# The stores of the value tiles move from the queue of ScalarE to the queue of SyncE

## The chip, the core and the metric

The kernel runs on one core of one Trainium2 chip. The metric is the device time of one execution in microseconds (us), the lower the better. Times inside an execution come from the hardware profiler and are counted from the first instruction.

## The reference

One macaron block over 4 x 1024 tokens of width 256: half a feed-forward, then attention with a compressive memory, then half a feed-forward again.

```python
x = x + 0.5 * ffn(layernorm(x), w_gate, w_up, w_down)       # hidden width 1024, silu(gate) * up
x = x + attn(layernorm(x), w_q, w_k, w_v, w_o, gate, memories, memory_norms)
x = x + 0.5 * ffn(layernorm(x), w_gate, w_up, w_down)
# attn: q, k, v = x @ w_q.T, x @ w_k.T, x @ w_v.T
#   local:  16 heads of 16, causal softmax(q k^T / 4) v
#   memory: sigma = elu(q) + 1; per memory m of 4: (sigma @ M_m) / clip(sigma @ norm_m), mixed by a softmax
#   out = (g * memory + (1 - g) * local) @ w_o.T, g = sigmoid(gate)
```

All arithmetic is in float32; the kernel splits operands into a high and a low part and multiplies in three products.

## The kernel before

Tokens are cut into 8 chunks of 512 (CHUNKS = 8, LAST = 7), and each chunk into 4 tiles of 128. The kernel has one hand-written instruction stream for each engine: TensorE (PE), VectorE (DVE), ScalarE (ACT), GpSimd (POOL) and SyncE (SP), which issues most DMAs. Each engine works in the order of its own stream, and semaphores (`Tally`) tie the streams together: a `wait_ge` holds everything behind it on that engine.

**Stage 1, rounds c = 0 to 7.** Round c does the first feed-forward of chunk c in eight steps j = 0 to 7 (gate and up products, silu, high part `hi`, low part `lo`), and then the down products in four tiles. Between the steps it does the attention's projections of the chunk before, k = c - 1: queries at j = 4, keys at j = 5, values at j = 6. Each of the four outputs o = 0 to 3 (two of queries, two of keys) is split into three bfloat16 parts: ACT makes `part_h` and `part_m`, POOL makes `part_l`; the streams on POOL take up `part_lo(k, 2)` and `part_lo(k, 3)` only behind `pool_lo` of step 6. SP stores the parts to DRAM in the fixed order h, m, l of o = 0, 1, 2, 3 (`project_chunk`).

**The value tiles.** PE makes four value tiles t = 0 to 3 in PSUM (`v_bank`). ACT copies each into `va`, which has two buffers (t % 2), and raises `v_free`; the tile is then stored to `v_dram`, 256 KB each. So the copies of tiles 2 and 3 wait for the stores of tiles 0 and 1 to land (`va_out`):

```python
act.wait_ge(va_out[t % 2].sem, va_out[t % 2].after(k * 2 + t // 2 - 1))
```

PE waits for all four copies before it goes on from the projections to the transposes of the next chunk's normed input and to the down products, since these reuse the banks:

```python
if k >= 0:
    pe.wait_ge(v_free.sem, v_free.after(k * CT + CT - 1))
if c < LAST:
    pe_xT(pe, ln_f, c + 1, main_bank[2:4])
```

The transposes also wait for `xn` of the next chunk, which DVE makes (line 478). In ACT's stream tiles 0 and 1 are copied at step 6, tiles 2 and 3 at step 7; between them stand silu of step 7 and `hi` of step 6 (line 585), behind them `hi` of step 7.

**The end of stage 1 (the tail).** The projections of chunk 7 follow the eighth round, amid the last memory products and the first scores. There ACT goes from the value copies to `norms_T`, which copies the memory norms' row `rawT` (line 1043), and a chain on DVE starts from it. After the stores of chunk 7 SP loads the operands of the second head group.

**Stage 2** is the local attention over 4 batches and 4 head groups, and **stage 3** the second feed-forward. The change touches neither.

Of the kernel before, what the change touches and what calls it, by code (L numbers as in the profile page):

```python
# [34 lines left out]
CT = 4  # L35
# [6 lines left out]
GROUPS, GH = 4, 4  # L42
# [207 lines left out]
def build(nc, x, wg, wu, wd, wq, wk, wv, wo, memT, norms, gate, out):  # L250
    ctx = ExitStack()
    with ctx:
        def sem(name):
            return ctx.enter_context(nc.semaphore(name))

        def sb(name, shape, dt=F32, where=ctx):
            return where.enter_context(nc.sbuf_tensor(name, shape, dt))
# [15 lines left out]
        v_dram = nc.dram_tensor("v_groups", [B, GROUPS, P, BT, GH * VW], F32, kind="Internal").ap()  # L273
# [26 lines left out]
        with ExitStack() as att:  # L300
# [15 lines left out]
            va = sb("va", [P, 2, HEADS, VW], F32, att)  # L316
# [106 lines left out]
        v_ready, v_free = Tally(sem("v_ready")), Tally(sem("v_free"))  # L423
        va_out = [Tally(sem(f"va_out{t}"), 1, 16) for t in range(2)]
# [236 lines left out]
        LAST = CHUNKS - 1  # L661
# [9 lines left out]
        def v_bank(k, t):  # L671
            at = tail_bank[t // 2] if k == LAST else main_bank[2 + t // 2]
            return at[:, (t % 2) * D:(t % 2 + 1) * D]
# [30 lines left out]
        def _(sp):  # L704
# [21 lines left out]
            def project_chunk(k):  # L726
                b, cc = k // 2, k % 2
                for o in range(2 * DK):
                    dst = q_parts if o < DK else k_parts
                    for s, done in enumerate((ph_done, pm_done, pl_done)):  # L730
                        sp.wait_ge(done.sem, done.after(k * 4 + o))
                        sp.dma_start(dst[s, (o % DK) * P:(o % DK + 1) * P, b * S + cc * CW:b * S + (cc + 1) * CW],
                                     part[s][:, o % 2, :]).then_inc(part_out[o % 2].sem, 16)

            def load(b, g):

                done = stack_in[g].sem

                def rows_of(parts, s, t0, n):
                    v = parts[s, g * GH * HD:(g + 1) * GH * HD, bass.ds(b * S + t0, n)]  # L740
                    return v.rearrange("(h d) t -> d h t", h=GH)

                for i in range(6):
                    rows = slice(i * HD, (i + 1) * HD)
                    for qc in range(2):
                        sp.dma_start(Q[g][rows, qc, :, :], rows_of(q_parts, Q_ROWS[i], qc * CW, CW)).then_inc(done, 16)
                    sp.dma_start(K[g][rows, :, :], rows_of(k_parts, K_ROWS[i], 0, S)).then_inc(done, 16)
                sp.dma_start(Vg[g][:, :, :], v_dram[b, g, :, :, :]).then_inc(done, 16)

            for k in range(LAST):  # L750
                project_chunk(k)
            for t in part_out + va_out:
                sp.wait_ge(t.sem, t.after(2 * LAST - 1))
            sp.wait_ge(ffn1.d_ready.sem, ffn1.d_ready.after(CHUNKS * CT - 1))
            load(0, 0)
            project_chunk(LAST)
            for t in part_out + va_out:
                sp.wait_ge(t.sem, t.after(2 * CHUNKS - 1))
# [192 lines left out]
        def _(act):  # L951
# [68 lines left out]
            def keys(k):  # L1020
                high(k, 2)
                high(k, 3)
                middle(k, 2)
                middle(k, 3)

            def values(k, ts):
                for t in ts:
                    act.wait_ge(v_ready.sem, v_ready.after(k * CT + t // 2 * 2 + 1))
                    act.wait_ge(va_out[t % 2].sem, va_out[t % 2].after(k * 2 + t // 2 - 1))
                    if k == 0 and t == 0:  # L1030
                        act.wait_ge(va_ones, 1)
                    act.activation(va[:, t % 2, :, 0:HD], v_bank(k, t).rearrange("p (h e) -> p h e", h=HEADS),  # L1032
                                   ACT.Copy).then_inc(v_free.sem, 1)
                for t in ts:
                    act.wait_ge(v_free.sem, v_free.after(k * CT + t))
                    act.dma_start(v_dram[k // 2, :, :, k % 2 * CT + t, :].rearrange("g p e -> p g e"),
                                  va[:, t % 2, :, :].rearrange("p (g h) e -> p g (h e)", g=GROUPS)
                                  ).then_inc(va_out[t % 2].sem, 16)

            def norms_T(k):  # L1040

                act.wait_ge(raw_ready.sem, raw_ready.after(k))
                act.activation(rawT_sb[:, :], raw_bank(k)[0:MEM, :], ACT.Copy,
                               accum_out=sums[:, k % 2:k % 2 + 1]).then_inc(rawT_done.sem, 1)
# [8 lines left out]
            for c in range(CHUNKS):  # L1053
                k = c - 1
                for j in range(FK):
                    act_silu(act, ffn1, c, j)
                    if j:
                        act_hi(act, ffn1, c, j - 1)
                    if c == 0:
                        weights(j)  # L1060
                    if k >= 0:
                        if j == 3:
                            act_xT(act, ln_p, k, xT_bank(k))
                        elif j == 4:
                            queries(k)
                        elif j == 5:
                            keys(k)
                        elif j == 6:
                            values(k, (0, 1))
                        elif j == 7:  # L1070
                            values(k, (2, 3))
                act_hi(act, ffn1, c, FK - 1)
                if c == 0:
                    memories_wo()
                if k >= 0:
                    norms_T(k)
                if c < LAST:
                    act_xT(act, ln_f, c + 1, main_bank[2:4])
                if c == 0:
                    act.activation(gate_e[:, :], gate_sb[:, :], ACT.Exp, scale=-1.0).then_inc(gate_step, 1)  # L1080
                if k >= 0 and k % 2:
                    memory_softmax(k // 2)
            act_xT(act, ln_p, LAST, xT_bank(LAST))
            queries(LAST)
            keys(LAST)
            values(LAST, (0, 1))
            values(LAST, (2, 3))
            norms_T(LAST)
            memory_softmax(B - 1)

# [44 lines left out]
        def _(dve):  # L1135
# [199 lines left out]
            def row_max(b, g, u, n, done):  # L1335

                G = b * GROUPS + g
                qt, h, nh, _, _, slot = UNITS[u]
                s = ring_at[ring_bank(n)][:, :].rearrange("p (h k) -> p h k", h=nh)
                col = qt // CT * MX + h * CT + qt % CT  # L1340
                dve.wait_ge(s_ready.sem, s_ready.after(G * NU + u))
                dve.tensor_reduce(part_mx[:, g % 2, col:col + (nh - 1) * CT + 1:CT, slot], s, AX.X,  # L1342
                                  ALU.max).then_inc(ring_free.sem, 1)
                if u in (NU0 - 1, NU - 1):
                    i = int(u == NU - 1)
                    dve.wait_ge(ring_free.sem, done)
                    if not first(G) and not first(G - 1):
                        dve.wait_ge(mT_ready.sem, mT_ready.after(2 * (G - 2) + i))
                    cols = slice(i * MX, (i + 1) * MX)
                    dve.tensor_reduce(rmx[:, g % 2, cols], part_mx[:, g % 2, cols, :], AX.X,  # L1350
                                      ALU.max).then_inc(mx_done.sem, 1)
# [417 lines left out]
```

## Time and profile before

| | |
|---|---|
| median of 3 runs | 1409.73 us (1406.96 to 1410.4) |
| the profiled execution | 1410.4 us, its span 1408.6 us |
| TensorE busy | 91% of the span |
| VectorE, ScalarE, GpSimd busy | 57%, 43%, 28% |
| mean granted clock of TensorE | 0.958 |

The busy shares are of the whole span; stage 1 ends at about 507 us, the tail at about 604 us. The span leaves out 1.8 us of the execution's time.

### The profile page before, as it was taken

What the parts mean: (1) busy time and instruction counts of PE and PEld (TensorE: products, weight loads), DVE (VectorE), ACT (ScalarE), POOL (GpSimd) and SP (SyncE); (2) the same over time, 40 slices, a digit from 0 to 9 for tenths busy, and PEclk for the clock granted to TensorE, in tenths of its full rate; (3) what the DMA queues carried; (4) which work ended last, traced back from release to release, by engine and by line L of the source; (5) the groups of instructions that cost most, each with busy time, mean ns of one, the idle gap of its engine ahead of it and who ended that gap; (6) DMA issues with size and microseconds to landing.
All of it is one profiled execution on the core that took longest, in us unless ns stands there. A gap on an engine that the chain in (4) does not pass through costs nothing.

```text
span 1408.6 us, 24830 instructions
## 1 busy us (share of the span) xinstructions
PE 1277.0 (91%) x8247; PEld 897.9 (64%) x8296; DVE 800.7 (57%) x1572; ACT 606.4 (43%) x938; POOL 394.9 (28%) x560
## 2 busy tenths in 40 slices
PE   6779797979798887689989998999998899999998
PEld 5768686868677675434434443444443688888887
DVE  5544453544445456868878886888883333333332
ACT  5353432334242412056656665666667422222222
POOL 2242314133222323222222221222222222322232
PEclk9899898999899988889999999999999999999999
DMA  7020202020101156454554654444400111011100
GB/s 269 1 62 18 71 8 68 8 68 24 53 30 46 45 94 118 64 71 69 89 83 67 88 89 70 69 69 69 77 10 24 38 30 28 17 30 30 30 8 22
DMA packets 90213, 78.32 MB, mean 56 GB/s; under 512 B 27904, under 2 KB 79104, under 8 KB 89856
## 3 DMA queue, kind: packets, MB, share of 16 engines
q1 hardware_dynamic: 73216, 68.59, 25.4%
q10 hardware_dynamic: 16896, 8.39, 2.1%
q8 instruction: 62, 1.02, 0.3%
q14 instruction: 39, 0.32, 0.1%
HBM read 47.19 MB, written 29.36 MB: 54 GB/s over the span
## 4 chain that ended last, share of the span: by engine, by line
PE 73%; issue 10%; DVE 5%; ACT 4%; DMA 3%; POOL 2%; SPq 1%; ACTq 0%; POOLq 0%; DVEq 0%
PE big L507 21%; PE bank L531 13%; PE bank L1662 10%; PE bank L1630 9%; PE big L1647 9%; PE bank L507 6%; DVE part_mx L1342 2%; PE bank L488 2%; DMA v_groups<-va 2%; ACT PT L1103 1%; PE bank L1627 1%; DVE X L1280 1%; DMA q_parts<-part_l 1%; POOL gT_l L651 1%; PE bank L1675 1%
## 5 line engine op out<-in xcount | busy, mean ns | idle before, releaser
L1342 DVE TENSOR_REDUCE part_mx<-bank 128x1 f32<-128x512 f32 (+2 forms) x576 | 365.5, 685 | 92.8 <-PE bank L1630 90.9
L1103 ACT ACTIVATE PT<-big 128x1024 f32<-128x1024 f32 (+3 forms) x384 | 298.8, 809 | 239.1 <-PE big L1647 236.2
L1630 PE MATMUL bank<-K,Q 96*128 96x128 bf16 (+2 forms) x1280 | 202.3, 267 | 12.2 <-DVE part_mx L1342 3.8
L1647 PE MATMUL big<-Q,K 99*128 99x512 bf16 (+3 forms) x768 | 190.1, 331 | 21.6 <-issue 17.6
L921 POOL TENSOR_SCALAR_AFFINE_SELECT PT<-PT 128x256 f32<-128x256 f32 x256 | 103.1, 405 | 352.1 <-ACT PT L1103 349.4
L579 ACT ACTIVATE silu<-big 128x512 f32<-128x512 f32 x128 | 76.4, 597 | 289.5 <-PE big L507 280.2
L1630 PEld LDWEIGHTS bank<-K,Q 96*128 96x128 bf16 x1280 | 100.5, 98 | 140.9 <-DVE part_mx L1342 78.8
L1662 PE MATMUL bank<-PT,Vg 128*32 128x512 f32 (+3 forms) x1536 | 166.0, 504 | 1.5 <-ACT PT L1103 1.3
L531 PE MATMUL bank<-wd_h,gT_h 128*128 128x256 f32 x512 | 151.0, 295 | 6.1 <-ACT va L1032 5.7
L651 POOL TENSOR_TENSOR gT_l<-silu,gT_h 128x512 fp32r<-128x512 f32 x64 | 84.6, 1322 | 229.7 <-ACT gT_h L585 229.7
L531 PE MATMUL bank<-wd_l,gT_h 128*128 128x256 f32 x512 | 147.2, 287 | 0.0
L531 PE MATMUL bank<-wd_h,gT_l 128*128 128x256 f32 x512 | 146.7, 287 | 0.0
L651 POOL TENSOR_TENSOR gT_l<-gated,gT_h 128x512 fp32r<-128x512 f32 x64 | 82.8, 1294 | 182.3 <-ACT gT_h L585 182.3
L1647 PEld LDWEIGHTS big<-Q,K 99*128 99x128 bf16 x768 | 67.2, 99 | 89.6 <-ACT PT L1103 38.5
L621 DVE TENSOR_TENSOR gated<-silu,big 128x512 f32<-128x512 f32 x64 | 44.1, 688 | 129.6 <-PE big L507 123.7
L531 PEld LDWEIGHTS bank<-wd_h,gT_h 128*128 128x128 f32 x512 | 102.1, 199 | 8.0 <-ACT va L1032 6.2
L507 PE MATMUL big<-xT_h,wg_h 128*128 128x512 f32 x256 | 101.4, 396 | 1.4 <-DVE xT_l L499 1.4
L531 PEld LDWEIGHTS bank<-wd_l,gT_h 128*128 128x128 f32 x512 | 101.8, 199 | 0.0
L531 PEld LDWEIGHTS bank<-wd_h,gT_l 128*128 128x128 f32 x512 | 101.2, 198 | 0.0
L507 PE MATMUL big<-xT_l,wg_h 128*128 128x512 f32 x256 | 100.6, 393 | 0.0
L507 PE MATMUL big<-xT_h,wg_l 128*128 128x512 f32 x256 | 100.4, 392 | 0.0
L507 PE MATMUL big<-xT_h,wu_h 128*128 128x512 f32 x256 | 99.8, 390 | 0.0
(213 smaller groups left out, 2065.8 us busy)
## 6 DMA issues: line engine op xcount, KB each, us to landing
Q<-q_parts SPq DMA_DIRECT2D x192, 64.0 KB, 5.0
K<-k_parts SPq DMA_DIRECT2D x96, 128.0 KB, 5.6
v_groups<-va ACTq DMA_DIRECT2D x32, 256.0 KB, 2.8
Vg<-v_groups SPq DMA_DIRECT2D x16, 512.0 KB, 8.5
X<-in_x SPq DMA_DIRECT2D x8, 512.0 KB, 8.4
o_groups<-Lg SPq DMA_DIRECT2D x16, 256.0 KB, 2.2
o_in<-o_groups SPq DMA_DIRECT2D x32, 128.0 KB, 2.6
out<-X SPq DMA_DIRECT2D x8, 512.0 KB, 2.9
```

The lines of the kernel that those rows point to most:

```text
L488: last = pe.transpose(at[k][:, t * P:(t + 1) * P], xn[:, t, k * P:(k + 1) * P], ident[:, :])
L507: last = pe.matmul(dst, wi(w[a], k), xi(x_[b], k), start=n == 0, stop=n == 3 * nk - 1)
L531: last = pe.matmul(dst, gT[a][:, j, t * P:(t + 1) * P], wds[b][:, j, :], start=j == 0 and n == 0, stop=j == FK - 1 and n == 2)
L579: act.activation(silu[:, j % 2, :], half(j % 2), ACT.Silu).then_inc(f.silu_done.sem, 1)
L621: dve.tensor_tensor(f.gated[:, j % 2, :], silu[:, j % 2, :], half(2 + j % 2), ALU.mult).then_inc(f.mul_done.sem, 1)
L651: pool.tensor_tensor(gT[1][:, j, :], f.gated[:, j % 2, :], gT[0][:, j, :].bitcast(F32), ALU.subtract).then_inc(f.lo_done.sem, 1)
L921: pool.affine_select(out=diag, in_=diag, compare_op=ALU.is_ge, fill=0.0, base=0, pattern=[[0, 2], [1, P]], channel_multiplier=-1).then_inc ...
L1103: act.activation(PT[:, h0:h0 + 2, 0:w], st[:, :, 0:w], ACT.Exp, scale=SCALE).then_inc(p_done.sem, 1)
L1342: dve.tensor_reduce(part_mx[:, g % 2, col:col + (nh - 1) * CT + 1:CT, slot], s, AX.X, ALU.max).then_inc(ring_free.sem, 1)
L1630: last = pe.matmul(s[:, j * nk * P:(j + 1) * nk * P], Q[g][0:PARTS, qt // CT, h0 + j, qt % CT * P:(qt % CT + 1) * P], K[g][0:PARTS, h0 + j ...
L1647: last = pe.matmul(big[pair][:, j * CW:j * CW + w], K[g][0:ROWS, h, kb * P:(kb + 1) * P], Q[g][0:ROWS, qc, h, CW - w:CW], start=True, stop ...
L1662: last = pe.matmul(bank[2][h * VW:(h + 1) * VW, CW - w:CW], Vg[g][:, kb, h * VW:(h + 1) * VW], PT[:, (i % 2) * GH + h, 0:w], start=i in FI ...
```

## The change

The four stores of a chunk's value tiles leave ACT's stream and go to the end of `project_chunk` in SP's stream, behind the twelve stores of the query and key parts. In the tail the four value tiles are handled by one call in place of two.

```diff
                         sp.dma_start(dst[s, (o % DK) * P:(o % DK + 1) * P, b * S + cc * CW:b * S + (cc + 1) * CW],
                                      part[s][:, o % 2, :]).then_inc(part_out[o % 2].sem, 16)
+                for t in range(CT):
+                    sp.wait_ge(v_free.sem, v_free.after(k * CT + t))
+                    sp.dma_start(v_dram[b, :, :, cc * CT + t, :].rearrange("g p e -> p g e"),
+                                 va[:, t % 2, :, :].rearrange("p (g h) e -> p g (h e)", g=GROUPS)
+                                 ).then_inc(va_out[t % 2].sem, 16)
@@ in act.values
                     act.activation(va[:, t % 2, :, 0:HD], v_bank(k, t).rearrange("p (h e) -> p h e", h=HEADS),
                                    ACT.Copy).then_inc(v_free.sem, 1)
-                for t in ts:
-                    act.wait_ge(v_free.sem, v_free.after(k * CT + t))
-                    act.dma_start(v_dram[k // 2, :, :, k % 2 * CT + t, :].rearrange("g p e -> p g e"),
-                                  va[:, t % 2, :, :].rearrange("p (g h) e -> p g (h e)", g=GROUPS)
-                                  ).then_inc(va_out[t % 2].sem, 16)
@@ the tail on ACT
             keys(LAST)
-            values(LAST, (0, 1))
-            values(LAST, (2, 3))
+            values(LAST, range(CT))
             norms_T(LAST)
```

## Rows read from the trace of the kernel before

**Rows 1.** The page's summary of the chain that ended last, by line.

```profile
PE big L507 21%; PE bank L531 13%; PE bank L1662 10%; PE bank L1630 9%; PE big L1647 9%; PE bank L507 6%; DVE part_mx L1342 2%; PE bank L488 2%; DMA v_groups<-va 2%; ACT PT L1103 1%; PE bank L1627 1%; DVE X L1280 1%; DMA q_parts<-part_l 1%;
```

**Rows 2.** Waits of TensorE, 80 to 508 us: total us, times, longest.

```profile
PE bank L488 <- issue: 47.5, 6, 7.9
PE bank L531 <- ACT va L1032: 5.7, 1, 5.7
```

**Rows 3.** Timeline of TensorE, first instruction behind the wait, rounds 1, 6 and 7.

```profile
105.77 1.94 PE L488 MATMUL bank<-ident,xn 128*128 128x128 f32 x8 [7.94 <-issue]
...
429.06 1.94 PE L488 MATMUL bank<-ident,xn 128*128 128x128 f32 x8 [7.92 <-issue]
...
493.43 0.58 PE L531 MATMUL bank<-wd_h,gT_h 128*128 128x256 f32 x1 [5.70 <-ACT va L1032]
```

**Rows 4.** Timeline of ScalarE in round 6: start, us, what, [idle before].

```profile
422.58 0.94 ACTq L1036 DMA_DIRECT2D v_groups<-va  x2
423.71 0.60 ACT L579 ACTIVATE silu<-big 128x512 f32<-128x512 f32 x1 [0.89 <-POOL gT_l L651]
...
425.02 0.38 ACT L1032 ACTIVATE va<-bank 128x256 f32<-128x256 f32 x1 [0.20 <-DMA v_groups<-va]
425.89 0.38 ACT L1032 ACTIVATE va<-bank 128x256 f32<-128x256 f32 x1 [0.48 <-DMA v_groups<-va]
...
429.59 0.63 ACT L585 ACTIVATE gT_h<-silu 128x512 fp32r<-128x512 f32 x1 [3.31 <-DVE silu L621]
```

**Rows 5.** Timeline of VectorE in round 6, the norm that the transposes need.

```profile
425.02 3.93 DVE L478 TENSOR_SCALAR xn<-X,mv_f,rstd_f 128x256 f32<-128x256 f32 x4 [2.55 <-POOL rstd_f L471]
```

**Rows 6.** Timeline of GpSimd in round 6, low parts of steps 6 and 7.

```profile
424.90 1.26 POOL L651 TENSOR_TENSOR gT_l<-silu,gT_h 128x512 fp32r<-128x512 f32 x1
426.12 2.36 POOL L849 TENSOR_TENSOR part_l<-rest,part_m 128x512 bf16<-128x512 f32 x2
430.29 1.27 POOL L651 TENSOR_TENSOR gT_l<-silu,gT_h 128x512 fp32r<-128x512 f32 x1 [1.81 <-ACT gT_h L585]
```

**Rows 7.** Timeline of SyncE, the last part store of rounds 1 and 6.

```profile
105.42 0.45 SPq L732 DMA_DIRECT2D k_parts<-part_l  x1
...
428.70 0.45 SPq L732 DMA_DIRECT2D k_parts<-part_l  x1
```

**Rows 8.** Waits of SyncE's queue, 424 to 430 us.

```profile
SPq L732 <- POOL part_l L849: 6.6, 1, 6.6
```

**Rows 9.** Time from issue to landing of the value stores (line 1036), all 32.

```profile
DMA to landing us min/median/max: 2.4/2.8/3.7
```

**Rows 10.** The page's DMA issues, last part store: times issued, KB, median us to landing.

```profile
k_parts<-part_l SPq DMA_DIRECT2D x16, 128.0 KB, 2.4
```

**Rows 11.** Timelines of ScalarE and SyncE in round 7.

```profile
492.99 0.38 ACT L1032 ACTIVATE va<-bank 128x256 f32<-128x256 f32 x1 [0.86 <-DMA v_groups<-va]
...
495.70 0.46 SPq L732 DMA_DIRECT2D k_parts<-part_l  x1
```

**Rows 12.** Timelines of ScalarE, VectorE and SyncE in the tail.

```profile
541.38 1.75 ACTq L1036 DMA_DIRECT2D v_groups<-va  x2
545.57 0.38 ACT L1032 ACTIVATE va<-big 128x256 f32<-128x256 f32 x1 [0.61 <-DMA v_groups<-va]
546.58 0.59 ACT L1043 ACTIVATE rawT_sb<-big 4x512 f32<-4x512 f32 x1 [0.63 <-ACT va L1032]
...
547.29 0.15 DVE L1249 TENSOR_TENSOR total<-sums 4x1 f32<-4x1 f32 x1 [1.16 <-ACT rawT_sb L1043]
...
541.48 1.58 SPq L732 DMA_DIRECT2D k_parts<-part_h  x1
```

**Rows 13.** Stretches of rounds 6 and 7: busy us (instructions), granted clock, DMA share, GB/s.

```profile
421.20:429.06 7.86, 0.00 (x1) 0.03 (x1) 4.72 (x6) 3.50 (x9) 6.05 (x6) 0.79 0.58 166
429.06:433.00 3.94, 3.94 (x20) 3.94 (x21) 1.78 (x3) 3.40 (x6) 1.27 (x1) 0.55 0.30 101
...
493.43:497.40 3.97, 3.97 (x18) 3.97 (x19) 0.00 (x0) 1.20 (x3) 2.93 (x3) 0.50 0.87 264
```

## Prediction, made before the change was run

> **What bounds the kernel now.** I read the page's chain first. TensorE holds it: the matmul lines fill most of it, but it also passes through the value stores, 2% of the span, some 27 us [rows 1]. So the moved transfers touch the path, and the question is by how much. Next I asked what TensorE waits for in stage 1, from 80 to 508 us, where the stores lie. There are just two kinds of wait: six of 7.9 us, one in each of rounds 1 to 6, and one of 5.7 us in round 7 [rows 2]. All stand at the same place in the code, behind the step that waits for the four value copies (`v_free`).
>
> The six waits are put down to "issue", so I looked for what came last. In round 6 the last value copy starts at 425.89 and takes 0.38, so `v_free` is complete at 426.27 [rows 4]. VectorE's norm of the next chunk runs from 425.02 to 428.95 [rows 5], and TensorE's transposes start at 429.06 [rows 3], right behind it. So in rounds 1 to 6 the norm ends the wait, and the value copies have 429.06 - 426.27 = 2.8 us to spare. In round 7 there is no next chunk and no norm: TensorE starts at 493.43 [rows 3], 0.06 us behind the last copy (492.99 + 0.38) [rows 11]. There the copies have nothing to spare.
>
> Then I asked where SP is when the tiles are ready, for the change puts the stores behind all its part stores. In round 6 ScalarE issues the first pair from 422.58 on [rows 4]. SP issues its last part store at 428.70 [rows 7], as it waited 6.6 us for GpSimd's low parts [rows 8]. These two low parts run from 426.12 to 428.48, behind the low part of step 6 [rows 6]. They hold SP, and that order doesn't change.
>
> **What is removed.** ScalarE loses its issues, 0.94 us for a pair [rows 4], in 16 pairs, some 15 us. Ahead of step 7's silu this is worth nothing: the silu waits for GpSimd, until 423.71 [rows 4], and the issues would be over at 423.52. Behind the second pair ScalarE is idle 3.3 us until VectorE's product comes [rows 4]. So in rounds 1 to 6 I put the gain at nothing; the cover is GpSimd's low part and VectorE's norm, and if both were gone it could be 0.9 us a round.
>
> **What is added.** SP gets four issues a chunk of about 0.49 us each, the spacing of its part stores; it waits most of the time, so this by itself costs nothing. What counts is when the first pair lands, because `va` has two buffers and copies 2 and 3 wait for it. The steps, in round 6:
>
> - The last part store is issued at 428.70, the first value store 0.49 later, at 429.19.
> - On ScalarE's queue the stretch from the first issue (422.58) to the end of the last copy (426.27) took 3.69 us: two issues, the landing of the pair, the copy. I take the same on SP's queue, plus 0.1 because the three part stores issued just before still move data; they come 0.49 apart at 128 KB each. That gives `v_free` at 432.98.
> - TensorE starts 0.06 later, at 433.04 in place of 429.06: +4.0 us. The 2.8 us to spare are used up: the copies are 6.7 us later.
>
> The distance from SP's last part store to TensorE's start is 0.35 us in round 1 and 0.36 in round 6 [rows 3, 7], and the same in three of the other four; in the fourth it is 0.04 us, which adds 0.3. **Rounds 1 to 6 come to 6 x 4.0 + 0.3 = 24.3 us.**
>
> Round 7 has no slack. The last part store is at 495.70 [rows 11], perhaps 0.3 earlier once ScalarE's issues no longer run beside SP's. So the first value store goes at 495.9 to 496.2, and `v_free` comes at 499.7 to 500.0, against 493.37: **+6.4 us.**
>
> What is late next? Queued behind the two waiting copies on ScalarE are `hi` of step 7, the norms' row and the next chunk's `xT_h`. Before, `hi` ran at 429.59, 0.53 us after TensorE's start, and its low part on GpSimd ended at 431.56, 2.5 us after it [rows 4, 6]. Now `hi` starts about when TensorE does, and the low part ends 1.3 + 0.6 = 1.9 us after the start. The down products ask for it only after the 1.94 us of transposes and 21 matmuls. So it doesn't add to the wait; `xT_h` waits for the transposes as before. Stores 2 and 3 are issued 6.7 us later than before and have the next 40 us. SP's next store is in the next round. Each round thus moves as a block, and nothing of one round's delay is hidden in the next.
>
> **The tail.** Before, ScalarE issues the first pair at 541.38, both issues taking 1.75 us in place of 0.94, and SP's store beside them takes 1.58 [rows 12]. The last copy starts at 545.57, and the norms' row only at 546.58, 0.63 us idle behind the second pair of issues; VectorE had waited 1.16 us for it [rows 12]. Now SP has its last three part stores, 0.49 apart from 541.48 on [rows 12], behind it at about 542.95, so the last copy ends at 542.95 + 3.79 = 546.7, 0.8 later, and the issues that held the norms' row are gone, 0.6 back. **Net +0.2 us.** The loads of the second group start some 0.5 us later, but are wanted only some 25 us later.
>
> **The sum.** 24.3 + 6.4 + 0.2 = 30.9 us. The profiled execution took 1410.4 us (1408.6 of span and 1.8 around it), which gives 1441.3; it is 0.7 above the median of the runs, so against the median it is 1440.6. I take 1441.
>
> **The bounds.** The landing is what the trace doesn't show on this queue. Of 32 value stores the quickest took 2.4 us, the slowest 3.7 [rows 9]; the part store just ahead lands in 2.4 in the median [rows 10]. With 2.4 for the second store the copies end 0.47 + 2.4 + 0.4 = 3.3 us after the first issue, 0.5 a round less than taken; with 3.7 it is 4.6, 0.8 more. Seven rounds and the tail: 30.9 - 4 to 30.9 + 6.4, that is 1436 to 1447. I take the middle since the typical pair, not a single store, was measured in round 6.
>
> **The clock.** TensorE is idle for 7.9 us already, its granted clock is 0.79 of full over that gap, and it restarts at half, 1.2 GHz: 0.55 in the mean over the next 3.94 us in round 6, and 0.50 over 3.97 us in round 7, whose gap was only 5.7 us [rows 13]. The low stretch is there after either gap, so I price the longer one (12 us) at nothing for the clock. The Trainium skill, page "TensorE: Matmul & The Clock Gate", section "Loop structure matters more than you think", says that a long DMA wait ahead of matmuls makes them run at the low clock. The trace agrees, since 0.50 was granted after such a wait. By that rule alone each restart would be charged to the longer wait; by the rows it was paid before.
>
> **Rivals.**
>
> 1. *The move is hidden.* TensorE waited in this place anyway, SP is mostly idle and the traffic is the same. For it: 2.8 us to spare in six rounds. Against it: the copies are 6.7 us later by the order of SP's stream, and the norm's end (428.95) lies ahead of the first issue (429.19). It would give 1410. The Trainium skill, page "DMA: Bandwidth & Descriptors", section "Issuing engines are not separate DMA queues", says that transfers issued by different engines run on the same DMA engines, and that issuing from several only saves the sequencer's time. Of the transfer by itself this would make no change; what stands ahead of the issue is outside it.
>
> 2. *Faster.* ScalarE's freed 0.94 us ahead of silu of step 7 pulls `hi`, GpSimd's parts and VectorE's norm forward, up to 0.9 us in seven rounds: 1410.4 - 6.3 = 1404. It decides only if the pair has landed and been copied by 429.0, which needs the first issue on SP by 425.3; SP is then still waiting for a low part that ends at 427.3. And the silu waits for GpSimd until 423.71, not for the issues.
>
> 3. *Dearer.* The longer gap lengthens the stretch at half clock: another 4 us at 1.2 in place of 2.4 GHz would cost 2 us more in each of seven rounds: 1455. For it: the clock was 0.79 over the present gap, so it had only fallen part of the way through. Against it: gaps of 5.7 and 7.9 us are followed by nearly the same stretch [rows 13].
>
> **How the numbers follow.** The forecast has 0.82, hidden 0.05, faster 0.03, dearer 0.10. The range takes the bounds of the landing and some 2 us at either end for the spread of runs (1406.96 to 1410.4) and part of rival 3: 1433 to 1450. Rounds are told from no change at 0.3%, about 4 us: slower has 0.82 + 0.10 = 0.92, same 0.05, faster 0.03.
>
> **What the profile should show.** TensorE's wait ahead of the transposes at 11.9 us in place of 7.9, and 12.1 in place of 5.7 in round 7; its releaser ScalarE's last value copy. That copy waits for the store some 7 us longer, and ScalarE shows no issues of its own. Value stores on SP directly behind the last low part, landing in 2.4 to 3.3 us. Silu of step 7 unchanged, against silu of step 6. Stages 2 and 3 of the same length. The prediction is wrong if the stores land well above 3.3 us, if the down products wait for GpSimd, or if the low clock lasts longer.

## The result, and the profile after

The changed kernel takes 1441.46 us (median of 4 runs, 1439.72 to 1442.26) against 1408.35 us (1406.48 to 1410.4): a ratio of 1.0233, 95% interval 1.0212 to 1.0253. The forecast was 1441. The profiled execution took 1441.83 us, its span is 1440.1 us, 31.5 above that of the kernel before.

What TensorE waits for in stage 1, 80 to 545 us (total us, times, longest), beside [rows 2]:

```profile
PE bank L488 <- ACT va L1037: 71.8, 6, 12.3
PE bank L531 <- ACT va L1037: 11.9, 1, 11.9
```

The six waits now carry the name of the value copy; before, the norm came last and they were "issue". Together they are 83.7 us against 53.2, which is +30.5 of the span's +31.5.

TensorE behind the wait in rounds 1, 6 and 7, the instructions of [rows 3]:

```profile
110.50 1.97 PE L488 MATMUL bank<-ident,xn 128*128 128x128 f32 x8 [11.89 <-ACT va L1037]
...
452.80 1.97 PE L488 MATMUL bank<-ident,xn 128*128 128x128 f32 x8 [11.88 <-ACT va L1037]
...
523.08 0.58 PE L531 MATMUL bank<-wd_h,gT_h 128*128 128x256 f32 x1 [11.92 <-ACT va L1037]
```

Round 6 on SyncE's queue, beside [rows 7]: the four value stores directly behind the last part store.

```profile
447.12 0.33 SPq L732 DMA_DIRECT2D k_parts<-part_l  x1
447.49 0.43 SPq L732 DMA_DIRECT2D k_parts<-part_h  x1
447.97 0.45 SPq L732 DMA_DIRECT2D k_parts<-part_m  x1
448.46 0.45 SPq L732 DMA_DIRECT2D k_parts<-part_l  x1
448.95 4.18 SPq L736 DMA_DIRECT2D v_groups<-va  x4
```

The same stretch on ScalarE, beside [rows 4]:

```profile
441.95 0.65 ACT L1037 ACTIVATE va<-bank 128x256 f32<-128x256 f32 x2
443.48 0.60 ACT L579 ACTIVATE silu<-big 128x512 f32<-128x512 f32 x1 [0.89 <-POOL gT_l L651]
443.97 0.62 ACT L585 ACTIVATE gT_h<-silu 128x512 fp32r<-128x512 f32 x1
451.49 0.38 ACT L1037 ACTIVATE va<-bank 128x256 f32<-128x256 f32 x1 [6.90 <-DMA v_groups<-va]
452.36 0.38 ACT L1037 ACTIVATE va<-bank 128x256 f32<-128x256 f32 x1 [0.49 <-DMA v_groups<-va]
452.64 0.62 ACT L585 ACTIVATE gT_h<-silu 128x512 fp32r<-128x512 f32 x1
```

Tiles 0 and 1 are ready at 442.60, but their stores go at 448.95 and some 0.5 us later. The third copy sits idle 6.90 us for the first of them; before it was 0.20. The silu still comes 0.89 us behind GpSimd's low part, as in [rows 4]: nothing on ScalarE moved forward by the issues it lost. And `hi` of step 7 starts 0.16 us ahead of TensorE, so it holds nothing.

How long the stores take from issue to landing, all 32, beside [rows 9], and the stretches of [rows 13] now (busy us on the five engines, granted clock, DMA share, GB/s):

```profile
DMA to landing us min/median/max: 2.3/2.4/2.8
```

```profile
440.91:452.80 11.89, 0.01 (x2) 0.01 (x1) 5.21 (x6) 3.62 (x10) 6.04 (x6) 0.71 0.33 99
452.80:456.80 4.00, 4.00 (x22) 4.00 (x23) 1.39 (x2) 3.50 (x6) 1.26 (x1) 0.60 0.47 131
...
523.08:527.05 3.97, 3.97 (x18) 3.97 (x19) 0.00 (x0) 1.03 (x3) 1.28 (x1) 0.50 0.47 132
```

The tail on ScalarE, VectorE and GpSimd, and the last stores on SyncE, beside [rows 12]:

```profile
576.92 0.38 ACT L1037 ACTIVATE va<-big 128x256 f32<-128x256 f32 x1 [0.47 <-DMA v_groups<-va]
577.20 0.57 ACT L1043 ACTIVATE rawT_sb<-big 4x512 f32<-4x512 f32 x1
...
581.51 1.95 DVE L1265 TENSOR_SCALAR wmem<-rexp,rnorm,g_mem 128x4 f32<-128x4 f32 x1
...
579.92 3.51 POOL L902 MEMSET K<- 3x4096 bf16 x1 [7.74 <-DMA v_groups<-va]
...
571.46 1.04 SPq L732 DMA_DIRECT2D k_parts<-part_h  x1
...
573.52 4.18 SPq L736 DMA_DIRECT2D v_groups<-va  x4
```

The tail starts 29.98 us later than before (571.46 against 541.48). In the time of the kernel before, the norms' row thus starts at 547.22 and not 546.58, and the first product weighted by `wmem` (VectorE's `X` operation) at 583.72 - 29.98 = 553.74 and not 552.83: +0.9 us. The small operation on `wmem`, four columns wide, takes 1.95 us and ends at 583.46, when GpSimd's memset of key ones ends (583.43). In the kernel before it takes 1.75 us and the ends lie as close, 552.56 and 552.54. That memset starts when the last value store has landed.

### The profile page after: what moved, and what is told of

It is laid out like the page before. It is cut to its first block, busy times and chain, and to the rows that moved or that the text cites. A ratio compares the mean times of both kernels' runs of the same rounds, so it can differ in the third digit from the quotient of the medians.

```text
span 1440.1 us, 24830 instructions
## 1 busy us (share of the span) xinstructions
PE 1277.1 (89%) x8247; PEld 897.4 (62%) x8296; DVE 801.6 (56%) x1572; ACT 607.0 (42%) x938; POOL 394.8 (27%) x560
## 4 chain that ended last, share of the span: by engine, by line
PE 71%; issue 11%; POOL 5%; DVE 5%; ACT 3%; DMA 2%; SPq 2%; POOLq 0%; DVEq 0%; ACTq 0%
PE big L507 20%; PE bank L531 13%; PE bank L1661 10%; PE bank L1629 9%; PE big L1646 9%; PE bank L507 6%; DVE part_mx L1341 2%; PE bank L488 2%; DMA v_groups<-va 2%; POOL part_l L854 2%; ACT PT L1102 1%; PE bank L1626 1%; DVE X L1279 1%; POOL gT_l L651 1%; SPq L732 1%
## 5 line engine op out<-in xcount | busy, mean ns | idle before, releaser
L488 PE MATMUL bank<-ident,xn 128*128 128x128 f32 x184 | 30.5, 320 | 82.3 <-ACT va L1037 71.8
```

What stands on the lines that cost most here:

```text
L488: last = pe.transpose(at[k][:, t * P:(t + 1) * P], xn[:, t, k * P:(k + 1) * P], ident[:, :])
```

## Experiments

### Same queue, earlier place

```diff
                     for s, done in enumerate((ph_done, pm_done, pl_done)):
+                        if o == 2 and s == 2:
+                            value_stores((0, 1))
                         sp.wait_ge(done.sem, done.after(k * 4 + o))
...
-                for t in range(CT):
+                value_stores((2, 3))       # the same wait and store as in the change
```

> Edit: the value stores stay on SP's queue, but the first pair is placed ahead of SP's wait for the low part of output 2; the second pair stays last. My theory (what costs is the place in SP's order, not SP's queue): the first pair can be issued right after the first copies, as before the change, so the last copy ends some 3.7 us later, TensorE waits 7.9 us in rounds 1 to 6 and about 5.7 in round 7, and the time is 1409 give or take 3 us. Rival 'the queue': the stores are slower or dearer on SP's queue wherever they stand, and most of the 31 us stays: 1430 to 1441. Rival 'ScalarE relieved': with the issues gone from ScalarE and no lateness left, it would show a gain: about 1403.

1407.15 us against 1406.85, ratio 1.0002 (0.9993 to 1.0011). TensorE's waits are those of the kernel before. SyncE's queue in round 6 of this kernel:

```profile
419.81 0.33 SPq L742 DMA_DIRECT2D k_parts<-part_m  x1
421.95 0.93 SPq L732 DMA_DIRECT2D v_groups<-va  x2
426.73 0.34 SPq L742 DMA_DIRECT2D k_parts<-part_l  x1
```

```profile
PE bank L488 <- issue: 47.5, 6, 7.9
PE bank L531 <- ACT va L1043: 5.6, 1, 5.6
```

The pair goes in the pause in which SP waits for GpSimd. All value stores are on SP's queue, and the whole 2.3% is gone: what costs is the place in the order. The kernel also has ScalarE's issues removed and no lateness left, and gains nothing that its interval (0.9993 to 1.0011) can tell.

### The other queue, the late moment

```diff
+            def store(k, ts):
                 for t in ts:
                     act.wait_ge(v_free.sem, v_free.after(k * CT + t))
+                    act.wait_ge(pl_done.sem, pl_done.after(k * 4 + 3))
                     act.dma_start(...)
             def values(k, ts):
+                store(k, (0, 1) if 2 in ts else ())
                 ... the copies of ts
+                store(k, (2, 3) if 2 in ts else ())
```

> Edit: the value stores are issued by ScalarE as before the change, but in step 7 and only once the low part of output 3 is done, which is when SP reaches its last part store. My theory (the moment of issue sets the cost, whichever engine issues): the first issue comes about 0.7 us sooner than SP's after the change, so TensorE waits some 3.3 us longer than before in rounds 1 to 6 and 5.5 us in round 7, plus about 1 us in the tail: 26 us, 1435, within 1431 to 1440. Rival 'the queue': ScalarE's queue keeps the time of before, 1409.

1440.7 us against 1406.85, ratio 1.0239 (1.0224 to 1.0255), the same as the change within the intervals. Round 6 on ScalarE:

```profile
447.27 1.01 ACTq L1030 DMA_DIRECT2D v_groups<-va  x2
450.50 0.38 ACT L1041 ACTIVATE va<-bank 128x256 f32<-128x256 f32 x1 [6.97 <-DMA v_groups<-va]
```

The mechanism holds, and ScalarE's queue doesn't save it. The size was missed, 5.7 us above the 1435 expected and outside its range of 1431 to 1440: the first store took 3.2 us from issue to the copy that waits for it, against 2.54 in the changed kernel (448.95 to 451.49). Its neighbours are different: here SP's last part stores are issued beside it (446.43 to 447.85), there they were ahead of it. What was gained by the earlier issue was lost by the time of the copy; that the stores beside it are the reason was not tried.

### Four buffers

```diff
+        def v_buf(t):
+            return va[:, t, :, :] if t < 2 else elu[:, t - 2, :].rearrange("p (h e) -> p h e", h=HEADS)
...
-                    act.wait_ge(va_out[t % 2].sem, va_out[t % 2].after(k * 2 + t // 2 - 1))
+                    act.wait_ge(va_out[t].sem, va_out[t].after(k - 1))
+                    if t >= 2:
+                        act.wait_ge(sl_done.sem, sl_done.after(k * DK + t - 2))
+                        act.activation(v_buf(t)[:, :, HD:VW], va[:, t - 2, :, HD:VW], ACT.Copy)
... # and VectorE waits for the stores before it reuses elu
```

> Edit on the changed kernel: tiles 2 and 3 are copied into two buffers of their own (the array of elu, free by then; their columns of ones are copied in too), so that no copy waits for a store; the stores stay last in SP's order. My theory (the late stores cost only through the two buffers): the copies end at about 426.0 in round 6, the norm bounds again, TensorE waits 7.9 us in rounds 1 to 6 and 5.0 in round 7; in the tail the norms' row comes 2 to 3 us sooner, of which 1 to 2 us reach the end: 1407, within 1404 to 1410. Rival 'the queue or the traffic': 1430 to 1441.

1407.34 us against 1406.85, ratio 1.0005 (0.9996 to 1.0015), with the stores still last in SP's order. TensorE waits:

```profile
PE bank L488 <- issue: 47.5, 6, 7.9
PE bank L531 <- ACT elu L1049: 5.0, 1, 5.0
```

So the late stores cost only because two buffers had to hold four tiles. The gain I expected in the tail (1 to 2 us) did not come: the copies are sooner, but `wmem` runs from 548.54 to 551.43, 2.89 us, and ends with the memset (547.90 to 551.41), which waits for the late stores.

### What the clock costs

Products without use fill TensorE's wait, in the changed kernel (n = 90 in each round) and in the one before (n = 56, in round 7 40):

```diff
+                    pe.wait_ge(rest_done.sem, rest_done.after(k * 4 + 3))
+                    for _ in range(n):
+                        pe.matmul(down_bank(0), gT[0][:, 0, 0:P], wds[0][:, 0, :], start=True, stop=True)
                 if k >= 0:
                     pe.wait_ge(v_free.sem, v_free.after(k * CT + CT - 1))
```

> Edit on the changed kernel: 90 products into a free bank, results unused, fill TensorE's wait ahead of the transposes in rounds 1 to 7 (0.117 us each at full clock, 10.5 of 11.9 us). Theory 'the clock was paid before': TensorE restarts at full clock, and the half-clock stretch of 4 us, worth 1.9 us a round, is saved: 13 us, 1428. Filling the shorter gap of the kernel before then saves the same 13 us. Rival 'the longer gap is dearer': the saving here is 15 us or more above that in the kernel before.

> Edit on the kernel before: products into a free bank fill TensorE's shorter wait (56 in rounds 1 to 6, 40 in round 7, 0.117 us each at full clock, so 6.6 of 7.9 and 4.7 of 5.7 us). Theory 'the clock was paid before': the half-clock stretch that is saved is the same as in the changed kernel, where the fillers brought 11 to 12 us (1441.5 to 1429.8); so 1395 give or take 3. Rival 'the longer gap is dearer': here they bring clearly less, 1403 or more.

On the changed kernel: 1429.81 us, ratio 1.0164 (1.0150 to 1.0178), so the fillers save 0.69% of the time of the kernel before (1.0233 less 1.0164). On the one before: 1398.25 us, ratio 0.9927 (0.9913 to 0.9940), a saving of 0.73%. The two savings, 9.7 and 10.3 us, don't differ within the intervals: nothing shows the longer gap to be dearer for the clock. Round 6 with fillers in the changed kernel, the gap's stretch and the one behind it:

```profile
431.50:444.00 12.50, 12.04 (x98) 10.82 (x96) 5.97 (x7) 4.41 (x9) 6.30 (x7) 1.00 0.31 97
445.33:449.30 3.97, 3.97 (x35) 3.97 (x36) 1.40 (x3) 3.27 (x6) 1.29 (x1) 1.00 0.51 136
```

35 matmuls in the 3.97 us behind the gap at 2.4 GHz, against 22 in 4.00 us at a mean of 0.60. The savings are below the 13 us expected, and the kernel before with fillers came out just above its range of 1392 to 1398. In the changed kernel the fillers didn't keep the clock up in every round: in round 3, behind a pause of 2.15 us, it was 0.63 over 3.61 us (237.89 to 241.50).

### Work moved into the wait

The down products of tile 0 need neither the value banks nor the norm, so blocks 0 to 6 of them can go ahead:

```diff
                 if k >= 0:
+                    pe.wait_ge(rest_done.sem, rest_done.after(k * 4 + 3))
+                    pe_down(pe, ffn1, c, 0, down_bank(0), range(7))
                     pe.wait_ge(v_free.sem, v_free.after(k * CT + CT - 1))
...
-                    pe_down(pe, ffn1, c, t, down_bank(t))
+                    pe_down(pe, ffn1, c, t, down_bank(t), range(7 if k >= 0 and t == 0 else 0, FK))
```

> Edit on the kernel before: the down products of tile 0 for hidden blocks 0 to 6 (21 matmuls, 2.5 us at full clock) go ahead of the wait for the value copies; block 7 follows behind the transposes. My theory (the wait for the value copies and the norm stands ahead of work that doesn't need either): 2.5 us of work moves into each gap, and the gap is cut in two, which may keep the clock up: 3 to 5 us a round, 1406.9 - 28 = 1379, within 1372 to 1392. Rival: TensorE then waits for the low part of block 7 or in another place as long as it gained: 1400 or more.

1406.89 us against 1408.49, ratio 0.9992 (0.9983 to 1.0001): the 28 us expected did not come, and the time is that of the rival (1400 or more). TensorE's waits, and the clock in round 6 (the moved work, the pause ahead of the transposes, what follows them):

```profile
PE bank L531 <- POOL gT_l L652: 26.5, 21, 2.9
PE bank L488 <- issue: 12.6, 6, 2.2
```

```profile
416.50:421.50 5.00, 2.24 (x17) 1.78 (x15) 2.35 (x3) 3.00 (x8) 4.26 (x5) 1.00 0.38 105
421.50:423.87 2.37, 0.15 (x3) 0.03 (x1) 2.37 (x4) 0.00 (x0) 1.79 (x2) 0.71 0.97 278
423.87:429.20 5.33, 4.62 (x20) 4.25 (x21) 3.07 (x8) 3.43 (x6) 1.26 (x1) 0.50 0.23 76
```

The pauses moved to the low parts and to the norm, so the waits of 53.2 us shrank only to 39.1. The clock fell in the pause ahead of the transposes, and the half-clock stretch behind it was 5.33 us. In the kernel before that stretch differs from round to round, so all six count: over the 8 us from the first transpose on, the granted clock has a mean of 0.69 in rounds 1 to 6 before and 0.60 here. That is 0.09 x 8 = 0.7 us a round at full speed, an estimate from these rows; the two kernels with fillers below test it. The same edit on the changed kernel with four buffers:

> Edit on the changed kernel: four value buffers as in four_sp, and the down products of tile 0, blocks 0 to 6, ahead of the waits as in down_early. If the late stores cost only through the two buffers, it comes to the time of down_early or 1 us below, and beats the kernel before by 2% though the stores stand last in SP's order: 1378. If something else of the move costs, it is 10 us or more above down_early.

1407.67 us against 1408.49, ratio 0.9988 (0.9979 to 0.9997). The 1378 expected is missed as in its twin; that the two agree says once more that with four buffers nothing of the move is left that these intervals can tell.

Then fillers (6, 15, 17 and 11 in rounds 1 to 6; 6, 18, 2 and 20 in round 7) in the pauses between the moved products and behind the transposes, on the kernel before and on the changed one with four buffers:

> Edit on the kernel before: down products of tile 0 moved ahead of the waits as in down_early, and products without use in the remaining pauses between them. In down_early the granted clock fell to 0.50 behind the last pause and stayed there for 5.3 us (0.55 for 3.9 us before), which ate the 2.5 us of moved work. Theory 'the clock ate it': with the pauses filled TensorE stays at 2.4 GHz and both gains show, some 1.9 us for the clock and 1.0 to 2.0 for the moved work a round: 1408.5 - 24 = 1385, within 1380 to 1390. Rival 'the moved work is worth nothing here': 1398, the time of fill_before.

> Edit on the changed kernel: four value buffers, moved down products, and the same fillers. If the place of the stores in SP's order costs only through the two buffers, it comes to within 2 us of down_fill: 1385. Otherwise it is 10 us or more above.

1392.67 us, ratio 0.9893 (0.9878 to 0.9909), and 1393.18 us, ratio 0.9902 (0.9887 to 0.9917). Both are above the range of 1380 to 1390. Beside the fillers alone (0.9927) the moved work brings 0.3%, some 5 us where 7 to 14 were expected; without fillers it brought 0.1%. The difference, some 4 us, is about what the estimate gives and not much more than the intervals. TensorE has hardly a wait left in the first of the two:

```profile
PE bank L531 <- POOL gT_l L652: 3.3, 14, 0.4
PE bank L488 <- issue: 1.7, 6, 0.3
```

but the 11 fillers behind the transposes stand where it would otherwise wait for the last low part. That part needs VectorE's product of step 7, which stands behind the norm. The last kernel puts the product ahead of the norm, and leaves out these 11 fillers:

```diff
-                    if j == 6 and c < LAST:
+                    if j == 7 and c < LAST:
                         if k >= 0:
                             dve.wait_ge(ln_p.xTr_done, (k + 1) * DK)
                         dve_norm(dve, ln_f, c + 1, c + 1)
```

> Edit on down_fill: VectorE makes the product of step 7 ahead of the next chunk's norm, not behind it, and the fillers behind the transposes go. In down_fill TensorE hardly waits, but moved work brought only 5.6 us beside fill_before, since block 7 of the first down tile waits for the low part, which waits for that product behind the 3.9 us norm (in the kernel before: product at 428.9, low part until 431.6). Theory: VectorE was idle 2.55 us ahead of the norm, the product fits there, the low part is done at 429.7, and block 7 follows the transposes directly: 1.4 to 2 us in each of six rounds, 1392.7 - 10 = 1382, within 1378 to 1386. Rival: the product delays the norm by its 0.7 us, or GpSimd's order delays the low part, and the time stays at 1390 to 1396.

1387.23 us against 1407.72, ratio 0.9854 (0.9837 to 0.9870), the fastest of all and 1.5% under the kernel before, but 5 us above the 1382 expected and above its range of 1378 to 1386. VectorE in round 6:

```profile
405.96 0.69 DVE L622 TENSOR_TENSOR silu<-silu,big 128x512 f32<-128x512 f32 x1 [1.89 <-ACT silu L580]
406.65 4.93 DVE L478 TENSOR_SCALAR xn<-X,mv_f,rstd_f 128x256 f32<-128x256 f32 x4
```

The norm grew from 3.93 to 4.93 us and ends 1.0 us later than it did (counted from the first value copy, 403.77 here, 422.18 before), as TensorE's new pause of 1.25 us ahead of the transposes shows. Why it grew was not tried. GpSimd worked beside it from 406.53 to 411.43, nearly all of its time; before, it did so for 3.46 of the 3.93 us.

### The tail by itself

```diff
-                for t in range(CT):
+                for t in range(CT if k == LAST else 0):        # SP: only chunk 7; ACT issues the others
```

> Only the stores of chunk 7, in the tail, move to SP's queue; rounds 1 to 7 keep ScalarE's issues. By the trace of the changed kernel the tail makes 0.9 us of the 31.5: 1409.4, a ratio of 1.0007, which the interval may not tell from 1. In the profile the operation on wmem ends some 0.9 us later after the end of round 7 than before the change. Prediction's own term: 0.2 us.

1409.31 us against 1407.36, ratio 1.0013 (1.0004 to 1.0022): the tail costs something, and 0.9 us lies within the interval. In the trace, counted from the tail's first store of output 3 (539.37 and 541.48), the first exponential of stage 2 starts 0.92 us later than before the change.

The last kernel is the changed one with GpSimd's memset moved:

```diff
-            pool.memset(K[1][PARTS:ROWS, :, :], 1.0).then_inc(k_ones, 1)   # behind the last value store
...
+                    if first_rows:                                          # behind the first row maxima
+                        pool.memset(K[1][PARTS:ROWS, :, :], 1.0).then_inc(k_ones, 1)
```

> Edit on the changed kernel: in the tail GpSimd's memset of the ones of the second group's keys no longer runs when the value stores have landed but behind the first row maxima, so VectorE's small operation on wmem (1.95 us, ending within 0.1 us of the memset's end) runs without it. Theory (the memset holds the operation, and the tail's 0.9 us of lateness came through it): wmem takes 0.2 us, and the tail is some 1.5 us shorter: 1440.0. Rival (the operation is slow by itself, the tail's lateness is the norms' row alone): wmem stays at 1.9 us and the time at 1441.5.

1440.38 us against 1408.49, ratio 1.0225 (1.0211 to 1.0239). VectorE in this kernel:

```profile
581.71 0.29 DVE L1268 TENSOR_SCALAR wmem<-rexp,rnorm,g_mem 128x4 f32<-128x4 f32 x1
583.37 1.00 DVE L1282 SCALAR_TENSOR_TENSOR X<-big,coef,X 128x256 f32<-128x256 f32 x2 [1.14 <-PE big L507]
```

`wmem` takes 0.29 and not 1.95 us, so the memset does hold it. But 1.14 us go back at once: VectorE waits for TensorE's memory products. Counted from the store of output 3 (571.37 here, 571.46 in the changed kernel), the first weighted product starts only 0.26 us sooner, and the first exponential 0.12 us (634.61 and 634.82). TensorE was slower here than in the changed kernel over the same products, the changed kernel's row first:

```profile
579.94:583.90 3.96, 3.96 (x15) 3.04 (x12) 3.82 (x8) 0.00 (x0) 3.49 (x1) 0.70 0.63 116
579.90:583.40 3.50, 3.50 (x12) 2.83 (x11) 2.25 (x8) 0.00 (x0) 0.00 (x0) 0.50 0.58 118
```

So the run shows the hold, and not that the hold is what the tail costs; with the clock of the changed kernel it might have given back more. The time can't be told from that of the changed kernel.

## Why the prediction was right, and where it missed

**What bounds, and the slack.** Held. Rounds 1 to 6 were bound by the norm and round 7 by the copies, and the change made the copies the last in all seven.

**The first issue and the landing.** Round 6: last part store to first value store 0.49 us, as said; from there to the end of the last copy 448.95 to 452.74, 3.79 us, which is the 3.69 + 0.1 of the forecast. That a pair would take as long on SP's queue was the one thing that the trace of before couldn't show, and it held in six of seven rounds: landings of 2.3 to 2.8 us, narrower than ScalarE's 2.4 to 3.7. In round 3 the same stretch took 4.19 us.

**The terms.** The waits grew by 24.3 us in rounds 1 to 6 (forecast 24.3) and 6.2 in round 7 (forecast 6.4). That the first sum is met to a tenth is partly luck. The 0.3 us that the forecast added for the fourth round did not come: its wait grew by 3.98 us like the others, since SP issued the last part store 1.34 us behind the first low part's and not 1.67. Round 3 made up for it with 4.39 us. The rest of the 31.5 are small ones. The start-up ahead of round 1 was 0.75 us longer, without any part of the change in it. The first 48 down products of rounds 1 to 6, from the first start to the last end, took 42.0 us in place of 43.7. The tail took 0.9, stages 2 and 3 together 0.6. Without the start-up and the two stages, which the edit doesn't touch, 30.1 us are left of the 31.5, against 30.9 forecast. That the total is this near is again partly luck: the errors of the terms, up to 1.7 us, have either sign.

**The tail was mis-sized,** 0.9 us in place of 0.2. First, I took SP's slow part store (1.58 us) as the work of ScalarE's issues beside it; with these gone it still took 1.04, and the first value store came at 543.54 in the old time and not 542.95. Second, I named the loads of the second group as the work behind the last landing and found them harmless, and overlooked GpSimd's memset, which waits for the same landing and holds VectorE's `wmem`. The kernel with only the tail's stores moved has the same lateness, 0.92 us, by itself. The kernel with the memset elsewhere shows the hold, but the tail was hardly shorter for it, since TensorE's memory products, which follow the norms' row, came last there. So the row comes 0.64 us late and the memset's end 0.9 us, and which of them makes how much of the tail's 0.9 us stays open.

**The clock.** "Nothing for the longer gap" held, though the reason given for it was thin. The forecast compared two stretches of some 4 us, and both kernels show that the low stretch differs from round to round. Round 1 over the 8 us from the first transpose on, the kernel before and the changed one:

```profile
105.77:113.77 8.00, 8.00 (x46) 8.00 (x47) 2.81 (x6) 2.15 (x5) 1.27 (x1) 0.62 0.15 51
110.50:118.50 8.00, 8.00 (x53) 8.00 (x54) 2.42 (x5) 2.22 (x5) 1.26 (x1) 0.74 0.24 68
```

Rounds 1 to 7 have 0.62 to 0.78 there before and 0.63 to 0.81 after, with means of 0.70 and 0.72. So these rows show no cost of the longer gap for the clock, and the down products' 1.7 us fit this spread. Fillers save 9.7 us at the long gap and 10.3 at the short one. The Trainium skill, page "TensorE: Matmul & The Clock Gate", section "Loop structure matters more than you think", says that a long DMA wait ahead of matmuls makes them run at the low clock. The trace of the changed kernel agrees, 0.50 over 3.97 us behind the wait of 11.92 us, and so does that of the kernel before, 0.50 behind 5.70 us: it had been paid already.

**The rivals.** Hidden: refuted by the result. ScalarE relieved: refuted by the kernel with the earlier place, 1.0002. Dearer through the clock: refuted by the granted clock above and by the fillers. The Trainium skill, page "DMA: Bandwidth & Descriptors", section "Issuing engines are not separate DMA queues", says that transfers run on the same DMA engines whichever engine issues them. The runs agree: SP at the early place 1.0002, ScalarE at the late moment 1.0239.

## What to carry to other kernels

A transfer moved to an idle queue inherits that queue's order: look at what stands ahead of it there and when that is released, not at how busy the queue is. If a buffer is reused, the price is the delay of its landing less the slack at the place where the consumer waits, once a round. And before one fills a wait on TensorE with useful work, it pays to see whether the remaining pauses still let the clock fall, and which other chain ends at the same moment.

## What the runs showed of the hardware

- A four-column operation of VectorE was held until a memset of GpSimd ended, to within 0.05 us, in four kernels: 1.75, 1.95, 1.71 and 2.89 us, and 0.29 us with the memset elsewhere. Reductions of VectorE that read PSUM ran on beside the same memset (1.28 us for two), and so did a reciprocal on 128x1 (0.15 us).
- TensorE's granted clock fell to half in a pause of 2.4 us that followed scattered work (2.24 us busy in 5.0), and the low stretch was then 5.33 us. Behind the fillers of the changed kernel, with TensorE busy all through the 9.7 us ahead, pauses of 1.76 us (round 6) and 2.90 us (round 2) left it at full, while 2.15 us (round 3) did not.
- The half-clock stretch behind one and the same wait (7.9 us, six times in the kernel before) was not one length: the granted clock over the next 8 us was 0.62 to 0.78.
